# Turning the first graph layer's input by a DMA transpose instead of by TensorE

## The chip, the core and the metric

The kernel runs on one core of a Trainium2 chip. The metric is the device time of one launch in microseconds; smaller is better. Three runs of the kernel before took 1274.11 to 1276.84 us, with a median of 1276.51 us.

## What is computed

128 graphs of 64 nodes with 384 features (D) go through two blocks. In each, the input is normalised over the features, clipped at zero, worked on, and added back:

```python
h = jnp.maximum(_layernorm(x), 0.0)
x = x + attention(h, adj, Wq, bq, Wk, bk, Wv, bv, beta)      # 12 heads, masked by adj
h = jnp.maximum(_layernorm(x), 0.0)
x = x + digcn(h, adj, Wl, bl, Ws, bs, Wr, br, ln_w, ln_b)    # two graph layers, below
# one graph layer:
u = einsum('bid,bjd->bij', h, h) / sqrt(D); delta = softmax(u) * adj
attn = delta / (delta.sum(-1) + 1e-10)
ctx = (attn * upper) @ (h @ wl.T + bl) + diag(attn) * (h @ ws.T + bs) + (attn * lower) @ (h @ wr.T + br)
h = relu(layernorm(ctx) * g + beta)
```

All products are made of float16 halves: a number is split into a high half and the rest (hi and lo), and three of the four products are summed.

## The kernel before, in words

A unit is four graphs, that is 256 nodes in two tiles (t) of 128; there are 32 units. The work on a unit is spread over four iterations: in iteration i the attention layer (stage A) works on unit i, the first graph layer (E) on unit i-1, the second (F) on unit i-2, and the output of unit i-3 is finished. Iterations run from -2 to 34; those from 4 to 29 are one loop, the others are written out. Each engine has its instructions in one fixed order within an iteration (the functions named `body`, one for each engine), and they meet by semaphores alone. Every DMA is issued by SyncE's queue (SP), in its own order, so that an issue whose data is not ready holds up all issues behind it.

The matrix products want features on partitions, while normalising leaves nodes on partitions. So each stage's input is turned once, into `hT_A`, `hT_E` and `hT_F` (128 x 3 chunks x 2 halves x 256 nodes, float16). Stage A is normalised and split by ScalarE with nodes on partitions (`norm_split`, lines 616 to 627: for each tile the high half, then the full value), GpSimd subtracts to get the low half (line 918), and one DMA transpose on SP (line 348) turns both halves. Stages E and F are normalised by ScalarE into a float32 tile (`norm_apply`, line 613: z1 for E, c_E in place for F), turned by TensorE into PSUM (`transposes`, line 404; fills TE and TF), and split on the way out of PSUM: for E by ScalarE (`relu_hi`, line 633) and VectorE (`relu_lo`, line 955).

The orders around the change, in one iteration, are these.

- TensorE: queries and keys of A (line 412, fills QK); values of tile 0 (line 422, V 0); transposes of E (TE); V 1; transposes of F (TF); the first weighings of E (line 450, DE 0 and DE 1), which need `hT_E`; scores (line 503); similarities (line 437); the weighings of F; the attention matrix turned (line 469); probabilities by values (`attend`, line 525); the rest of E's weighings; the contexts (line 484).
- SP: load `x_res` of unit i (line 322, after z1 is read out of it); spread the queries into `qx_both` (four DMAs, line 332, after q_lo); load `x_ln` of unit i+2 (line 341); turn `h_nat` into `hT_A` (line 348); copy the values (line 357); write and reload rows; turn the probabilities (line 382).
- VectorE: q_lo and k_lo, the output, `relu_lo`, the rest of k_lo, the values' low halves, then the statistics of `x_ln` (line 944, into mv), then the weighings of E, the score sums and maxima.
- GpSimd: among others the inverse root for A (lines 801 to 812, after mv), the low halves of E's weighings (line 836), the scores less their maximum (843), the probabilities' low halves (851), the adjacency weights (821, 827), the low halves of F's weighings, `x_res` plus the attention's output (line 904), the inverse roots for E's input ("1"), for F's end ("F"), h_nat's low halves (918), and the inverse root for E's end ("E"). The last gives the shift with which ScalarE normalises c_E (line 613) ahead of TF.

PSUM has eight banks; `FILLS`, `BANKS` and `last_read` say which product goes into which bank and what must have read it before.

Of the kernel before, what the change touches and what calls it, by code (L numbers as in the profile page):

```python
# [33 lines left out]
T = 2  # L34
# [23 lines left out]
def wround(r, which):  # L58
# [9 lines left out]
FILLS = (  # L68
    [("QK", k) for k in range(3)] + [("V", 0), ("TE", 0), ("TE", 1), ("V", 1), ("TF", 0), ("TF", 1)]
    + [("DE", 0), ("DE", 1)] + [("S", k) for k in range(4)] + [("U", 0), ("DE", 2)] + [("DF", k) for k in range(6)]  # L70
    + [("DE", 3), ("A", 0), ("O", 0), ("O", 1), ("DE", 4), ("DE", 5), ("CF", 0), ("CF", 1), ("CE", 0), ("CE", 1)]
)
BANKS = {
    "QK": (0, 1, 2), "V": (3, 6), "TE": (4, 5), "TF": (7, 0), "DE": (1, 4, 0, 0, 5, 2), "S": (5, 2, 3, 6), "U": (7,),
    "DF": (1, 4, 5, 2, 3, 6), "A": (7,), "O": (1, 4), "CF": (3, 6), "CE": (4, 7),
}
PER = {}
for _fill in FILLS:
    PER[_fill[0]] = PER.get(_fill[0], 0) + 1

LAG = {"QK": 0, "V": 0, "S": 0, "O": 0,
       "TE": 1, "DE": 1, "CE": 1, "TF": 2, "DF": 2, "CF": 2,
       "U": 1, "A": 1}
# [7 lines left out]
    "x_in": 16, "xres_in": 16, "adj0_in": 32, "adjs_in": 16,  # L91
    "qx_moved": 16 * HC, "x1_saved": 16, "x1_back": 16, "v_dup": 64, "stored": 16, "hA_turned": 16, "p_turned": 32,

    "hA_hi": 2, "hA_full": 2, "z1": 2, "zE": 2, "q_hi": 6, "tE_hi": 2, "tF_hi": 3, "tF_full": 3, "v_hi": 2,
    "u_exp": 1, "d_hiE": 4, "d_hiF": 4,
    "attn": 1, "a_hi": 1, "exp0": 2, "p_hi": 2,

    "q_lo": 6, "tE_lo": 2, "v_lo": 2, "a_lo": 1, "d_fullE": 4, "d_fullF": 4, "hsE": 2, "hsF": 2,
    "u_max": 1, "u_nmax": 1, "diag_sum": 1, "easum": 1, "den": 1, "rden": 1, "diag": 1,
# [5 lines left out]

    "d_loE": 4, "d_loF": 4, "tF_lo": 3, "hA_lo": 2, "m": 1, "ea": 1,
    "shift0": 1, "shift1": 1, "shiftE": 1, "rstd0": 1, "rstd1": 1, "rstdE": 1, "rstdF": 1,
# [4 lines left out]
def build(nc, x, adj, weights, cols, rows, biases, beta, out):  # L112
    U = x.shape[0] // UG
    ctx = ExitStack()
    with ctx:
        def sb(name, shape, dt=F32):
            return ctx.enter_context(nc.sbuf_tensor(name, shape, dt))
# [43 lines left out]
        y = sb("y", [P, T, D])  # L161

        z1 = sb("z1", [P, T, D])

        adjs = sb("adjs", [P, 2 * T, N])
# [49 lines left out]
        def live(u):  # L215
            return not isinstance(u, int) or 0 <= u < U
# [15 lines left out]
        def due(name, u, k=None):  # L232
            return u * COUNTS[name] + (COUNTS[name] if k is None else k)
# [22 lines left out]
        def last_read(g, k):  # L256

            return {
                "QK": ("q_lo", 2 * k + 2), "V": ("v_lo", k + 1), "S": ("s_sum", k + 1),
                "O": ("o_ready", k + 1), "TF": ("tF_hi", 2 + k),  # L260
                "TE": ("tE_lo", k + 1),
                "U": ("u_exp", 1), "A": ("a_lo", 1),
                "D" + g[1:]: (("hs" + g[1:], k // 3 + 1) if k % 3 == 2
                              else ("d_full" + g[1:], 2 * (k // 3) + k % 3 + 1)),
                "C" + g[1:]: ("c_ready" + g[1:], k + 1),
            }[g]
# [17 lines left out]
        def _(sp):  # L284
            def x_rows(u):
                return x.rearrange("b n d -> (b n) d")[bass.ds(u * UN, UN), :].rearrange("(t p) d -> p t d", p=P)
# [30 lines left out]
            def body(i):  # L317
                uO, v = i - 3, i - 1
                if live(i) and live(i - 1):
                    sp.wait_ge(sem["x1_saved"], due("x1_saved", i - 1))  # L320
                    sp.wait_ge(sem["z1"], due("z1", i - 1))
                    sp.dma_start(x_res[:, :, :], x_rows(i)).then_inc(sem["xres_in"], 16)
                if live(i):
# [73 lines left out]
        def _(pe):  # L397
# [132 lines left out]
            def body(i):  # L530
# [67 lines left out]
        def _(act):  # L598
# [29 lines left out]

            def relu_hi(g, stage_, u, hi_name):

                for b, chunks in enumerate(((0, 1), (2,))):
                    act.wait_ge(filled[g], nth(g, u, b))
                    nc.scalar.activation(hT[stage_][:, chunks[0]:chunks[-1] + 1, 0, :],
                                         ps(g, b)[:, 0:len(chunks) * UN].rearrange("p (c n) -> p c n", n=UN),
                                         ACT.Relu).then_inc(sem[hi_name], 1)

# [70 lines left out]
            def body(i):  # L707
                u0, uE, uF, uO, v = i, i - 1, i - 2, i - 3, i - 1
                if live(uE):
                    norm_apply("1", uE, z1, x_res, "z1")  # L710
                if live(u0):
# [4 lines left out]
                if live(u0):  # L716
                    query_key_hi(u0, 2)
                    value_hi(u0, 0)
                if live(uE):
                    relu_hi("TE", "E", uE, "tE_hi")  # L720
                if live(uO):
# [46 lines left out]
        def _(pool):  # L768
# [62 lines left out]
            def weigh_lo(stage_, u, t, graphs=range(G)):  # L831

                of = t if stage_ == "E" else 1 - t
                for gr in graphs:
# [3 lines left out]
                        .then_inc(sem["d_lo" + stage_], 1)  # L838

            def subtract_max(u, t):  # L840
# [14 lines left out]
            def body(i):  # L855
# [52 lines left out]
                if live(u0):  # L908
                    inverse_root("1", u0)
                if live(uF):  # L910
                    inverse_root("F", uF)
                if live(i + 2):
                    for t in range(T):
                        pool.wait_ge(sem["hA_full"], due("hA_full", i + 2, t + 1))
                        pool.wait_ge(sem["hA_hi"], due("hA_hi", i + 2, t + 1))
                        if live(i + 1):
                            pool.wait_ge(sem["hA_turned"], due("hA_turned", i + 1))
                        nc.gpsimd.tensor_tensor(h_nat[:, :, 1, t, :], x_ln[:, t, :].rearrange("p (c d) -> p c d", c=C),
                                                h_nat[:, :, 0, t, :], ALU.subtract).then_inc(sem["hA_lo"], 1)
                if live(uE):  # L920
                    inverse_root("E", uE)

            iterations(pool, body)
# [3 lines left out]
        def _(dve):  # L927
# [11 lines left out]
            def norm_stats(which, u, src, source_ready):  # L939
# [10 lines left out]
            def relu_lo(g, stage_, u, hi_name, lo_name):  # L950

                for b, chunks in enumerate(((0, 1), (2,))):
                    dve.wait_ge(sem[hi_name], due(hi_name, u, b + 1))
                    span = slice(chunks[0], chunks[-1] + 1)
                    nc.vector.scalar_tensor_tensor(hT[stage_][:, span, 1, :],
                                                   ps(g, b)[:, 0:len(chunks) * UN].rearrange("p (c n) -> p c n", n=UN), 0.0,
                                                   hT[stage_][:, span, 0, :], ALU.max, ALU.subtract)\
                        .then_inc(sem[lo_name], 1)

# [117 lines left out]
            def body(i):  # L1077
# [4 lines left out]
                if live(uO):  # L1082
                    output(uO)
                if live(uE):
                    relu_lo("TE", "E", uE, "tE_hi", "tE_lo")
                if live(u0):
# [90 lines left out]
```

## Time and profile before

| what | value |
|---|---|
| median of three runs | 1276.51 us |
| the profiled execution | 1276.22 us, of which the span is 1274.4 us |
| TensorE busy | 1181.5 us, 93% of the span |
| GpSimd, VectorE, ScalarE busy | 967.8, 956.1, 732.7 us |
| the 16 DMA engines, mean busy share | 52% |
| mean granted TensorE clock | 0.974 |

Times in the rows below are in us from the start of the span, unless marked ns. "x54" is the number of instructions merged in a row, and what stands in brackets at the end of a row is the idle time ahead of it and what ended it. PE is TensorE, ACT ScalarE, DVE VectorE, POOL GpSimd; SPq is SyncE's queue of DMA issues, whose rows give the time of issuing, not of the transfer.

### The profile page before, as it was taken

To read this page: it belongs to the slowest core of one execution; us is meant where nothing else is said; L and a number is where in the kernel's file an instruction comes from. 1 tells how busy PE (TensorE), PEld (TensorE's weight loads), DVE (VectorE), ACT (ScalarE), POOL (GpSimd) and SP (SyncE) were. 2 spreads that over 40 slices of the span, in tenths; PEclk is the share of its full clock that TensorE was granted. 3 is DMA by queue.
4 is the path that set the end of the run, shared out by engine and by line. 5 is a ranking of instruction groups with operands and counts; after the bars stand their busy time and mean duration, and the time that the engine had idled before them with its cause. 6 is when DMAs were issued, how large, how long until landed. Compare 5 with 4: busy or idle time off the path is not lost.

```text
span 1274.4 us, 45805 instructions
## 1 busy us (share of the span) xinstructions
PE 1181.5 (93%) x17024; PEld 845.6 (66%) x17024; DVE 956.1 (75%) x2116; ACT 732.7 (57%) x1662; POOL 967.8 (76%) x1207
## 2 busy tenths in 40 slices
PE   1279999999999999999999999999999999999774
PEld 1257766777777676777777767777677777776543
DVE  4546877777788777778877877788787777877753
ACT  4344565666556556665565566655656666565432
POOL 3266788888887788888777888877778888777753
PEclk9689999999999999999999999999999999999987
DMA  7655654556554455555544555645445555544311
GB/s 212 146 109 118 119 114 116 132 132 141 129 134 108 107 130 132 132 141 125 132 109 111 131 132 128 145 120 124 109 116 128 131 141 137 127 102 96 93 30 40
DMA packets 343933, 154.94 MB, mean 122 GB/s; under 512 B 290640, under 2 KB 335568, under 8 KB 343888
## 3 DMA queue, kind: packets, MB, share of 16 engines
q1 hardware_dynamic: 343888, 154.33, 52.0%
q8 instruction: 30, 0.49, 0.2%
q14 instruction: 15, 0.12, 0.0%
HBM read 52.83 MB, written 25.17 MB: 61 GB/s over the span
## 4 chain that ended last, share of the span: by engine, by line
PE 88%; DVE 3%; DMA 2%; SPq 2%; POOL 2%; issue 1%; ACT 1%; POOLq 0%; DVEq 0%; ACTq 0%
PE bank L450 30%; PE bank L422 22%; PE bank L412 14%; PE bank L503 5%; PE bank L484 5%; PE bank L525 4%; PE bank L437 3%; PE bank L404 3%; PE bank L469 1%; SPq L298 1%; DMA x_ln<-x 1%; DMA pT<-p_nat 1%; DMA hT_A<-h_nat 1%; POOL p_nat L851 0%; POOL x_res L904 0%
## 5 line engine op out<-in xcount | busy, mean ns | idle before, releaser
L1014 DVE TENSOR_TENSOR d_full<-bank,bias_rows 128x384 f32<-128x384 f32 x256 | 139.4, 554 | 101.2 <-PE bank L450 100.6
L450 PE MATMUL bank<-w_hi,hT_E 128*64 128x384 f16 x1536 | 207.3, 331 | 8.4 <-DVE c_E L1014 5.9
L450 PE MATMUL bank<-w_hi,hT_F 128*64 128x384 f16 x1536 | 200.7, 330 | 0.0
L412 PE MATMUL bank<-hT_A,w_hi 128*128 128x256 f16 x1152 | 193.4, 275 | 0.0
L412 PE MATMUL bank<-hT_A,w_lo 128*128 128x256 f16 x576 | 158.9, 276 | 25.8 <-DMA hT_A<-h_nat 25.8
L836 POOL TENSOR_TENSOR d_half_E<-d_full,d_half_E 128x384 f16<-128x384 f32 x128 | 116.0, 917 | 47.5 <-ACT d_half_E L644 47.3
L644 ACT CAST d_half_E<-d_full 128x384 f16<-128x384 f32 x128 | 64.1, 512 | 136.6 <-DVE d_full L1014 136.6
L836 POOL TENSOR_TENSOR d_half_F<-d_full,d_half_F 128x384 f16<-128x384 f32 x128 | 117.9, 942 | 22.2 <-ACT d_half_F L644 22.2
L450 PE MATMUL bank<-w_lo,hT_E 128*64 128x384 f16 x768 | 131.1, 329 | 0.0
L450 PEld LDWEIGHTS bank<-w_hi,hT_E 128*64 128x64 f16 x1536 | 94.6, 111 | 52.9 <-issue 25.1
L450 PE MATMUL bank<-w_lo,hT_F 128*64 128x384 f16 x768 | 127.2, 328 | 0.5 <-issue 0.5
L450 PEld LDWEIGHTS bank<-w_hi,hT_F 128*64 128x64 f16 x1536 | 87.5, 110 | 54.9 <-issue 20.0
L412 PEld LDWEIGHTS bank<-hT_A,w_hi 128*128 128x128 f16 x1152 | 113.9, 99 | 13.7
L689 ACT ACTIVATE p_nat<-s 128x768 f16<-128x768 f32 x64 | 53.9, 843 | 111.2 <-POOL s L843 111.0
L851 POOL TENSOR_TENSOR p_nat<-s,p_nat 128x768 f16<-128x768 f32 x64 | 104.7, 1656 | 10.3 <-ACT s L691 10.0
L871 POOL TENSOR_TENSOR x_res<-x_res,param_rows 128x768 f32<-128x768 f32 x32 | 58.2, 1818 | 68.1 <-DVE y L1074 66.7
L422 PE MATMUL bank<-w_hi,hT_F 128*128 128x384 f16 x384 | 104.7, 328 | 0.0
L422 PE MATMUL bank<-w_hi,hT_E 128*128 128x384 f16 x384 | 104.7, 328 | 0.0
L422 PE MATMUL bank<-w_hi,hT_A 128*128 128x384 f16 x384 | 103.9, 326 | 0.0
L613 ACT ACTIVATE z<-x_res,shift,rstd 128x384 f32<-128x384 f32 x64 | 41.8, 700 | 102.1 <-POOL shift L812 102.1
L843 POOL TENSOR_TENSOR s<-s,s_max 128x768 f32<-128x768 f32 x64 | 94.5, 1478 | 5.7 <-DVE s_max L1039 3.0
L412 PEld LDWEIGHTS bank<-hT_A,w_lo 128*128 128x128 f16 x576 | 56.9, 99 | 41.6 <-issue 34.9
(129 smaller groups left out, 3220.6 us busy)
## 6 DMA issues: line engine op xcount, KB each, us to landing
v_dup<-v_both SPq DMA_DIRECT2D x128, 198.0 KB, 3.8
x_ln<-x SPq DMA_DIRECT2D x32, 384.0 KB, 3.6
x_res<-x SPq DMA_DIRECT2D x32, 384.0 KB, 3.1
qx_both<-q_both SPq DMA_DIRECT2D x128, 96.0 KB, 2.3
out<-x_res SPq DMA_DIRECT2D x32, 384.0 KB, 2.5
x_old<-out SPq DMA_DIRECT2D x32, 384.0 KB, 4.9
out<-y SPq DMA_DIRECT2D x32, 384.0 KB, 4.3
adj<-adj SPq DMA_DIRECT2D x64, 64.0 KB, 2.4
```

Source lines behind the costliest of these rows:

```text
L412: last = nc.tensor.matmul(out_ap, wh[:, w, c, m * P:(m + 1) * P], h_[:, c, hh, node0:node0 + nodes], start=(n == 0), stop=(n == 3 * C - 1))
L422: last = nc.tensor.matmul(out_ap, h_[:, c, hh, t * P:(t + 1) * P], wh[:, w, c, :], start=(n == 0), stop=(n == 3 * C - 1))
L450: last = nc.tensor.matmul(out[side * N:(side + 1) * N, 0:D], h_[:, c, hh, at], wh[:, wround(r, which), c, :], start=(n == 0), stop=(n == 3 ...
L484: last = nc.tensor.matmul(ps(g, t)[own, 0:D], aT[:, ah, slot + t, own], d_half[stage_][:, t, gr, dh, :], start=(n == 0), stop=(n == 2))
L503: last = nc.tensor.matmul(dst, qx[qh][:, c * UG + graph, slot:slot + 2, :].rearrange("p h q -> p (h q)"), k_half[kh][:, c, graph * N:(grap ...
L644: nc.scalar.copy(d_half[stage_][:, t, gr, 0, :], d_full[:, of, gr, :])\
L689: nc.scalar.activation(p_nat[:, t, :, 0:4:3, :], s[:, t, :, :].rearrange("p a (g k) -> p a g k", g=G), ACT.Exp).then_inc(sem["p_hi"], 1)
L836: nc.gpsimd.tensor_tensor(d_half[stage_][:, t, gr, 1, :], d_full[:, of, gr, :], d_half[stage_][:, t, gr, 0, :], ALU.subtract)\
L843: nc.gpsimd.tensor_tensor(rows_of, rows_of, s_max[:, t, :].unsqueeze(2).to_broadcast([P, PAIRS * G, N]), ALU.subtract).then_inc(sem["s_sub ...
L851: nc.gpsimd.tensor_tensor(p_nat[:, t, :, 1:3, :], s[:, t, :, :].rearrange("p a (g k) -> p a g k", g=G), p_nat[:, t, :, 0:4:3, :], ALU.subt ...
L871: nc.gpsimd.tensor_tensor(x_res[:, :, :], x_res[:, :, :], param_rows[:, 0:1, :].to_broadcast([P, T, D]), ALU.add)\
L1014: nc.vector.tensor_tensor(dst, ps(g, 3 * t + which)[:, 0:D], bias_rows[:, r, which // 2, :], ALU.add)\
```

## The change

Stage E's input is now made as stage A's is. ScalarE writes the high half and the full value with nodes on partitions (`relu_split`, four instructions in place of the two of `norm_apply` and the two of `relu_hi`), GpSimd subtracts (`first_layer_lo`, two instructions), and SP issues a DMA transpose of the new tile `z_nat` into `hT_E`, between the load of `x_res` and the spreading of the queries. TensorE's six transposes of E, `relu_hi` and `relu_lo` are gone. TensorE does TF ahead of V 1 now. GpSimd's subtractions for `h_nat` are put apart: tile 0 ahead of the first low half of E's second tile, tile 1 at the end of the iteration.

```diff
 SP, body(i):
+                if live(uE):
+                    ...
+                    sp.wait_ge(sem["z_hi"], due("z_hi", uE))
+                    sp.wait_ge(sem["z_lo"], due("z_lo", uE))
+                    sp.dma_start_transpose(hT["E"]..., z_nat...).then_inc(sem["hE_turned"], 16)
                 if live(i):
                     sp.wait_ge(sem["q_lo"], due("q_lo", i, 3))
 TensorE, body(i):
                     values(i, 0)
-                if live(uE):
-                    pe.wait_ge(sem["z1"], due("z1", uE))
-                    transposes(i, "TE", "E", z1, uE)
-                if live(u0):
-                    values(i, 1)
                 if live(uF):
                     pe.wait_ge(sem["zE"], due("zE", uF))
                     transposes(i, "TF", "F", c_s["E"], uF)
+                if live(u0):
+                    values(i, 1)
                 if live(uE):
-                    pe.wait_ge(sem["tE_lo"], due("tE_lo", uE))
+                    pe.wait_ge(sem["hE_turned"], due("hE_turned", uE))
                     weigh_sides(i, "DE", "E", 0, 0, range(G))
 ScalarE:
+            def relu_split(u):
+                ...
+                for t in range(T):
+                    nc.scalar.activation(z_nat[:, :, 0, t, :], x_res[:, t, :]..., ACT.Relu, ...).then_inc(sem["z_hi"], 1)
+                    nc.scalar.activation(z1[:, t, :], x_res[:, t, :], ACT.Relu, ...).then_inc(sem["z_full"], 1)
 ScalarE, body(i):
-                    norm_apply("1", uE, z1, x_res, "z1")
+                    relu_split(uE)
...
-                    relu_hi("TE", "E", uE, "tE_hi")
 GpSimd:
+            def first_layer_lo(u, t):
+                pool.wait_ge(sem["z_full"], due("z_full", u, t + 1))
+                pool.wait_ge(sem["z_hi"], due("z_hi", u, t + 1))
+                ...
+                nc.gpsimd.tensor_tensor(z_nat[:, :, 1, t, :], z1[:, t, :]..., z_nat[:, :, 0, t, :], ALU.subtract)
 GpSimd, body(i):
                     weigh_lo("F", uF, 1)
+                if live(i + 2):
+                    attention_input_lo(i + 2, 0)
                     weigh_lo("E", uE, 1, (0,))
...
                     inverse_root("1", u0)
+                    first_layer_lo(u0, 0)
                     inverse_root("F", uF)
+                    first_layer_lo(u0, 1)
+                    inverse_root("E", uE)
-                if live(i + 2):
-                    ... (both tiles of h_nat)
+                    attention_input_lo(i + 2, 1)
-                    inverse_root("E", uE)
 VectorE, body(i):
-                    relu_lo("TE", "E", uE, "tE_hi", "tE_lo")
```

## Rows read from the trace of the kernel before

**Rows 1.** The page: busy time; and TensorE's waits within 170 to 1196 us.

```profile
PE 1181.5 (93%) x17024; PEld 845.6 (66%) x17024; DVE 956.1 (75%) x2116; ACT 732.7 (57%) x1662; POOL 967.8 (76%) x1207
...
PE bank L450 <- issue: 1.4, 5, 0.5
```

**Rows 2.** The chain that ended last: start, us, what; three iterations' starts, one TE and TF.

```profile
178.78 6.00 PE bank L412 x54
...
654.30 6.00 PE bank L412 x54
...
661.76 0.66 PE bank L404 x6
...
663.88 0.66 PE bank L404 x6
...
1130.33 6.00 PE bank L412 x54
```

**Rows 3.** SP's issues in one iteration, in order of time: start, us, what.

```profile
656.36 0.38 SPq L322 DMA_DIRECT2D x_res<-x  x1
659.98 2.79 SPq L332 DMA_DIRECT2D qx_both<-q_both  x4
663.09 0.39 SPq L341 DMA_DIRECT2D x_ln<-x  x1
663.97 2.10 SPq L348 DMA_TRANSPOSE hT_A<-h_nat  x1
...
676.40 3.28 SPq L382 DMA_TRANSPOSE pT<-p_nat  x2
```

**Rows 4.** VectorE in the same iteration: the statistics of x_ln.

```profile
666.51 1.02 DVE L944 BATCH_NORM_STATS2 stats<-x_ln 128x6 f32<-128x384 f32 x2 [0.60 <-DMA x_ln<-x]
667.63 0.25 DVE L948 BATCH_NORM_AGGREGATE mv<-stats 128x2 f32<-128x6 f32 x2
```

**Rows 5.** GpSimd in the same iteration.

```profile
656.12 0.23 POOL L801 TENSOR_SCALAR ve_F<-mv_F 128x2 f32<-128x2 f32 x1 [1.29 <-DVE mv_F L948]
...
657.11 1.78 POOL L918 TENSOR_TENSOR h_nat<-x_ln,h_nat 128x384 f16<-128x384 f32 x2
...
668.12 0.23 POOL L801 TENSOR_SCALAR ve<-mv 128x2 f32<-128x2 f32 x1
...
682.61 1.91 POOL L836 TENSOR_TENSOR d_half_F<-d_full,d_half_F 128x384 f16<-128x384 f32 x2 [0.33 <-ACT d_half_F L644]
685.89 0.92 POOL L836 TENSOR_TENSOR d_half_E<-d_full,d_half_E 128x384 f16<-128x384 f32 x1 [1.37 <-ACT d_half_E L644]
686.77 1.96 POOL L904 TENSOR_TENSOR x_res<-hT_full,x_res 128x384 f32<-128x384 f32 x2
...
691.12 0.20 POOL L812 TENSOR_TENSOR shift<-neg_mean,rstd 128x2 f32<-128x2 f32 x1
```

**Rows 6.** ScalarE in the same iteration: z, c_E, and the first and last of norm_split.

```profile
654.87 1.31 ACT L613 ACTIVATE z<-x_res,shift,rstd 128x384 f32<-128x384 f32 x2 [2.98 <-POOL shift L812]
...
660.25 1.31 ACT L613 ACTIVATE c_E<-c_E,shift_E,rstd_E 128x384 f32<-128x384 f32 x2 [1.03 <-POOL shift_E L812]
...
678.10 0.72 ACT L623 ACTIVATE h_nat<-x_ln,shift,rstd 128x384 f16<-128x384 f32 x1
...
679.90 0.70 ACT L626 ACTIVATE x_ln<-x_ln,shift,rstd 128x384 f32<-128x384 f32 x1
```

**Rows 7.** The two DMA transposes by line: time of issuing, ns, min/median/max.

```profile
L348 SPq DMA_TRANSPOSE hT_A<-h_nat x32: 1331/2092/3137, 18.9 to 1140.0; - x32
...
L382 SPq DMA_TRANSPOSE pT<-p_nat x64: 1282/1452/2571, 56.1 to 1190.7; - x64
```

**Rows 8.** DMA issues: count, KB each, median us from issue to landing.

```profile
x_ln<-x SPq DMA_DIRECT2D x32, 384.0 KB, 3.6
...
pT<-p_nat SPq DMA_TRANSPOSE x64, 3.9
...
hT_A<-h_nat SPq DMA_TRANSPOSE x32, 4.4
```

More of the change, by code:

```diff
@@ L68 @@
 FILLS = (
-    [("QK", k) for k in range(3)] + [("V", 0), ("TE", 0), ("TE", 1), ("V", 1), ("TF", 0), ("TF", 1)]
+    [("QK", k) for k in range(3)] + [("V", 0), ("TF", 0), ("TF", 1), ("V", 1)]
     + [("DE", 0), ("DE", 1)] + [("S", k) for k in range(4)] + [("U", 0), ("DE", 2)] + [("DF", k) for k in range(6)]
@@ L73 @@
 BANKS = {
-    "QK": (0, 1, 2), "V": (3, 6), "TE": (4, 5), "TF": (7, 0), "DE": (1, 4, 0, 0, 5, 2), "S": (5, 2, 3, 6), "U": (7,),
+    "QK": (0, 1, 2), "V": (3, 6), "TF": (7, 0), "DE": (1, 4, 0, 0, 5, 2), "S": (5, 2, 3, 6), "U": (7,),
     "DF": (1, 4, 5, 2, 3, 6), "A": (7,), "O": (1, 4), "CF": (3, 6), "CE": (4, 7),
@@ L81 @@
 LAG = {"QK": 0, "V": 0, "S": 0, "O": 0,
-       "TE": 1, "DE": 1, "CE": 1, "TF": 2, "DF": 2, "CF": 2,
+       "DE": 1, "CE": 1, "TF": 2, "DF": 2, "CF": 2,
        "U": 1, "A": 1}
@@ L91 @@
     "x_in": 16, "xres_in": 16, "adj0_in": 32, "adjs_in": 16,
-    "qx_moved": 16 * HC, "x1_saved": 16, "x1_back": 16, "v_dup": 64, "stored": 16, "hA_turned": 16, "p_turned": 32,
-    "hA_hi": 2, "hA_full": 2, "z1": 2, "zE": 2, "q_hi": 6, "tE_hi": 2, "tF_hi": 3, "tF_full": 3, "v_hi": 2,
+    "qx_moved": 16 * HC, "x1_saved": 16, "x1_back": 16, "v_dup": 64, "stored": 16, "hA_turned": 16, "hE_turned": 16, "p_turned": 32,
+    "hA_hi": 2, "hA_full": 2, "z_hi": 2, "z_full": 2, "zE": 2, "q_hi": 6, "tF_hi": 3, "tF_full": 3, "v_hi": 2,
     "u_exp": 1, "d_hiE": 4, "d_hiF": 4,
     "attn": 1, "a_hi": 1, "exp0": 2, "p_hi": 2,
-    "q_lo": 6, "tE_lo": 2, "v_lo": 2, "a_lo": 1, "d_fullE": 4, "d_fullF": 4, "hsE": 2, "hsF": 2,
+    "q_lo": 6, "v_lo": 2, "a_lo": 1, "d_fullE": 4, "d_fullF": 4, "hsE": 2, "hsF": 2,
     "u_max": 1, "u_nmax": 1, "diag_sum": 1, "easum": 1, "den": 1, "rden": 1, "diag": 1,
@@ L104 @@
     "ve0": 1, "ve1": 1, "veE": 1, "veF": 1,
-    "d_loE": 4, "d_loF": 4, "tF_lo": 3, "hA_lo": 2, "m": 1, "ea": 1,
+    "d_loE": 4, "d_loF": 4, "tF_lo": 3, "hA_lo": 2, "z_lo": 2, "m": 1, "ea": 1,
     "shift0": 1, "shift1": 1, "shiftE": 1, "rstd0": 1, "rstd1": 1, "rstdE": 1, "rstdF": 1,
@@ L163, in build @@
         z1 = sb("z1", [P, T, D])
+        z_nat = sb("z_nat", [P, C, 2, T, P], F16)
         adjs = sb("adjs", [P, 2 * T, N])
@@ L317, in body @@
             def body(i):
-                uO, v = i - 3, i - 1
+                uE, uO, v = i - 1, i - 3, i - 1
                 if live(i) and live(i - 1):
                     sp.wait_ge(sem["x1_saved"], due("x1_saved", i - 1))
-                    sp.wait_ge(sem["z1"], due("z1", i - 1))
+                    sp.wait_ge(sem["z_hi"], due("z_hi", i - 1))
+                    sp.wait_ge(sem["z_full"], due("z_full", i - 1))
                     sp.dma_start(x_res[:, :, :], x_rows(i)).then_inc(sem["xres_in"], 16)
+                if live(uE):
+                    if live(uE - 1):
+                        sp.wait_ge(filled["DE"], nth("DE", uE - 1, 5))
+                    sp.wait_ge(sem["z_hi"], due("z_hi", uE))
+                    sp.wait_ge(sem["z_lo"], due("z_lo", uE))
+                    sp.nop(nofuse=True)
+                    sp.dma_start_transpose(hT["E"][:, :, :, :].rearrange("p c x (t n) -> p (c x t) n", t=T),
+                                           z_nat[:, :, :, :, :].rearrange("p c x t d -> p (c x t d)"))\
+                      .then_inc(sem["hE_turned"], 16)
                 if live(i):
@@ L627, in norm_split @@
                                          scale=rstd["0"][:, t:t + 1]).then_inc(sem["hA_full"], 1)
[L629 to L635, printed above, removed]
+            def relu_split(u):
+                act.wait_ge(sem["shift1"], due("shift1", u))
+                act.wait_ge(sem["rstd1"], due("rstd1", u))
+                if live(u - 1):
+                    act.wait_ge(sem["hE_turned"], due("hE_turned", u - 1))
+                    act.wait_ge(sem["z_lo"], due("z_lo", u - 1))
+                for t in range(T):
+                    nc.scalar.activation(z_nat[:, :, 0, t, :], x_res[:, t, :].rearrange("p (c d) -> p c d", c=C), ACT.Relu,
+                                         bias=shift["1"][:, t:t + 1], scale=rstd["1"][:, t:t + 1])\
+                        .then_inc(sem["z_hi"], 1)
+                    nc.scalar.activation(z1[:, t, :], x_res[:, t, :], ACT.Relu, bias=shift["1"][:, t:t + 1],
+                                         scale=rstd["1"][:, t:t + 1]).then_inc(sem["z_full"], 1)
             def weigh_hi(stage_, u, t):
@@ L718, in body @@
                     value_hi(u0, 0)
-                if live(uE):
-                    relu_hi("TE", "E", uE, "tE_hi")
                 if live(uO):
@@ L838, in weigh_lo, with attention_input_lo @@
                         .then_inc(sem["d_lo" + stage_], 1)
+            def attention_input_lo(u, t):
+                pool.wait_ge(sem["hA_full"], due("hA_full", u, t + 1))
+                pool.wait_ge(sem["hA_hi"], due("hA_hi", u, t + 1))
+                if live(u - 1):
+                    pool.wait_ge(sem["hA_turned"], due("hA_turned", u - 1))
+                nc.gpsimd.tensor_tensor(h_nat[:, :, 1, t, :], x_ln[:, t, :].rearrange("p (c d) -> p c d", c=C),
+                                        h_nat[:, :, 0, t, :], ALU.subtract).then_inc(sem["hA_lo"], 1)
+            def first_layer_lo(u, t):
+                pool.wait_ge(sem["z_full"], due("z_full", u, t + 1))
+                pool.wait_ge(sem["z_hi"], due("z_hi", u, t + 1))
+                if live(u - 1):
+                    pool.wait_ge(sem["hE_turned"], due("hE_turned", u - 1))
+                nc.gpsimd.tensor_tensor(z_nat[:, :, 1, t, :], z1[:, t, :].rearrange("p (c d) -> p c d", c=C),
+                                        z_nat[:, :, 0, t, :], ALU.subtract).then_inc(sem["z_lo"], 1)
             def subtract_max(u, t):
@@ L909, in body @@
                     inverse_root("1", u0)
+                    first_layer_lo(u0, 0)
                 if live(uF):
                     inverse_root("F", uF)
-                if live(i + 2):
[L913 to L919, printed above, removed]
+                if live(u0):
+                    first_layer_lo(u0, 1)
                 if live(uE):
                     inverse_root("E", uE)
+                if live(i + 2):
+                    attention_input_lo(i + 2, 1)
             iterations(pool, body)
@@ L948, in norm_stats @@
                     nc.vector.bn_aggr(mv[which][:, t, :], stats[which][:, t, :]).then_inc(sem["mv" + which], 1)
[L950 to L958, printed above, removed]
             def similarity_max(v):
```

2 lines of the change are left out of this document (removed).

## The prediction

> **What bounds the kernel now.** I read the page's busy times first: TensorE is busy for 93% of the span, GpSimd for 76% [rows 1]. An average can hide a stage, so the next view was the chain that ended last, cut to a few iterations, and then TensorE's waits in the steady part. From 170 to 1196 us TensorE waited 1.4 us in all [rows 1], and the chain there is TensorE alone, piece after piece. The first piece of an iteration (queries and keys, line 412) starts at 178.78 us in iteration 4 and at 1130.33 in iteration 30 [rows 2]: 951.55 / 26 = 36.60 us for one iteration. So the kernel is bound by TensorE's work, and whatever leaves TensorE shortens the iteration, as long as nothing else needs more than the new 36.60 - 0.66 = 35.94 us. That second question decides this case. For it I read the order of time of SP, VectorE, GpSimd and ScalarE over one iteration, that of 654.30 us, and looked for closed rings: paths that start at an instruction of one iteration and end at the same instruction of the next. The longest ring sets the period.
>
> **What is removed from TensorE.** The six transposes of z are one chain piece of 0.66 us (at 661.76, and that of F at 663.88 is as long [rows 2]); there are 32 units, so 32 x 0.66 = 21.1 us at most. `relu_hi` and `relu_lo` go from ScalarE and VectorE; neither bounds anything there, and I give them nothing.
>
> **What is added, and where it stands in line.** ScalarE does four instructions on x_res in place of two: as `norm_split` does, at (679.90 - 678.10) / 3 = 0.60 us apart, the last lasting 0.70 [rows 6]. So the full value of tile 0 is there 1.30 us after the start, that of tile 1 after 2.50. GpSimd does the same subtraction as for h_nat, 1.78 / 2 = 0.89 us each [rows 5], the first after tile 0, the second behind the inverse root of F, which takes 657.11 - 656.12 = 0.99 us. GpSimd starts about 0.2 us after what it waited for (mv ready at 667.63 + 0.25 = 667.88 [rows 4], GpSimd at 668.12 [rows 5]: 0.24). From the start of z to both low halves: 1.30 + 0.2 + 0.89 + 0.99 + 0.89 = 4.27 us. The bounds are 4.07 (no such 0.2) and 4.47 (another 0.2 at the second subtraction).
>
> Only then can SP issue the new transpose, and behind it on SP's queue stand the four issues that spread the queries, the load of x_ln for unit i+2, and all else. Before, SP went from the x_res load (ending 656.36 + 0.38 = 656.74) to the query issues at 659.98 [rows 3]: it idled 3.24 us for q_lo, which comes from TensorE's products. That idle time is all the cover the new work has. The issue itself holds SP: hT_A's, of the same size (12 blocks of 128 x 128) and 0.88 us behind a 384 KB load, has a median of 2.09 us, pT's, of 12 blocks with little ahead of them, 1.45; the shortest of hT_A's is 1.33 [rows 7]. The new one stands some 1.8 us behind such a load, between the two; I take 1.8.
>
> **The ring that this closes.** x_ln's statistics are the first thing VectorE does after the values' low halves, and everything that GpSimd does in the middle of the iteration stands behind the inverse root made from them, down to x_res, z and the new subtraction of the same iteration:
>
> - from mv (667.88 [rows 4]) to the next start of z (shift at 691.12 + 0.20, then 0.03: 691.35 [rows 5]) 23.47 us, in which GpSimd idles once for TensorE's sake, 1.37 us ahead of 685.89. Into this gap goes one of the moved subtractions (0.89): F's low halves end at 684.52, so it ends at 685.41, and if TensorE has room by then, which it has when it no longer is the bound, E's low half starts at 685.45 and not at 685.89. I take 23.47 - 0.44 = 23.03; bounds 22.99 and 23.47.
> - z to the low halves: 4.27.
> - SP sees it, 0.1; issue of the transpose, 1.8; next wait, 0.1; four query issues, 2.79; to the x_ln issue 663.09 - 662.77 = 0.32 [rows 3].
> - x_ln until VectorE starts: 666.51 - 663.09 = 3.42 here [rows 3, 4], 3.6 as the median of all landings [rows 8]. I take 3.6.
> - statistics until mv: 667.88 - 666.51 = 1.37 [rows 4].
>
> Sum: 23.03 + 4.27 + 0.1 + 1.8 + 0.1 + 2.79 + 0.32 + 3.6 + 1.37 = 37.38 us. The same ring before was 23.47 + 1.31 for z [rows 6] + 0.2 + 0.38 for x_res + 0.1 + 2.79 + 0.32 + 3.42 + 1.37 = 33.36, that is 36.60 less SP's 3.24 of waiting, so the terms close. The change adds some 4 us to a ring that had 3.2 us to spare, in a kernel whose other bound sinks to 35.94.
>
> So the ring takes over, and TensorE waits 37.38 - 35.94 = 1.4 us in each iteration. Where: TF now stands 663.88 - 661.76 = 2.12 us earlier in TensorE's order [rows 2], and c_E is normalised from a shift that GpSimd makes behind the new subtractions; and the attention matrix comes from GpSimd's late chain. I expect TensorE to wait for ScalarE's c_E at line 404 and for ScalarE's attention matrix at line 469.
>
> The x_ln load is issued in iterations 2 to 29 within this ring: 27 periods, 27 x (37.38 - 36.60) = +21.1 us. At the start the x_ln load of iteration 1 comes about 2 us later, and as much is given back behind the last load; in the last full iteration the shift of c_E comes about 0.8 us later with nothing to hide it. I add 1. The profiled execution took 1276.2 us (its span 1274.4), 0.3 below the median of the runs shown: 1276.5 + 22 = 1298 us.
>
> With the bounds: short issue and response 36.49 (22.99 + 4.07 + 0.1 + 1.33 + 0.1 + 2.79 + 0.32 + 3.42 + 1.37), so 27 x -0.11 + 1 = -2, 1274 us; long ones 38.31 (23.47 + 4.47 + 0.1 + 2.09 + 0.1 + 2.79 + 0.32 + 3.6 + 1.37), so 27 x 1.71 + 1 = +47, 1324 us.
>
> **The transpose itself.** pT's 12 blocks land 3.9 us after their issue, hT_A's 12 after 4.4 [rows 8], so hT_E should be there 0.1 + 4.4 us behind the low halves. In the old rhythm that is 654.87 + 4.27 + 4.5 = 663.64 [rows 6], while TensorE gets to DE without the transposes at 663.88 [rows 2]: 0.2 us to spare, so nothing in the sum. The Trainium skill, page VectorE: DVE Perf Modes, section The three transpose paths, speaks against the change: it prices a 128 x 128 block at 390 ns on TensorE and 1309 ns by DMA, and its Rules for kernel authors say to use TensorE if the result may land in PSUM. By that, with the 12 blocks one after another, an estimate from the page is 15.7 us for the transfer, DE 11 us late in each iteration, and some 1570 us in all. The rows contradict the sum of single blocks (3.9 us for 12), and I give that way 0.01.
>
> **Rivals.**
>
> *TensorE stays the bound (faster).* For it: TensorE has no wait in the steady part now, and each piece of the ring is off its path today. Then an iteration takes 35.94 us plus a wait at TF: c_E is ready at 660.25 + 1.31 = 661.56 [rows 6], GpSimd's last inverse root starts about 0.3 us later than now, so 661.9, against TF's new place at 661.76, where TE stands now [rows 2]: 0.1 to 0.3 us. That gives 28 x (0.66 - 0.2) = 13 us less, 1264 us. Against it: the ring would have to be over 1.2 us shorter than its sum. Chance 0.12.
>
> *No difference.* The ring comes out at 36.5 to 36.7, which short issues (1.33) and the shorter x_ln time together would do: 1274 to 1279 us, the 0.2% that a measurement of this kernel can tell from nothing. Chance 0.08.
>
> *The turned input is late itself (slower, another place).* From the end of `attend` to DE TensorE has the path of z and the transpose beside it, with 0.2 us to spare. Were the landing 6.7 us (behind the x_res load's packets), 2.1 us would be missing: a period of 35.94 + 2.1 = 38.0 and 1276 + 27 x 1.4 = 1314 us, with TensorE waiting at line 450 for hT_E. It decides over the ring from a landing of 6.0 us on; hT_A, in like company, takes 4.4 [rows 8]. Chance 0.06.
>
> The ring as summed: 0.73. So slower 0.80 (0.73 + 0.06 + 0.01), the same 0.08, faster 0.12. The range from 1268 to 1318 us leaves out the upper end of the ring's bounds and most of the faster case.
>
> **What the profile after would show.** Right: on SP the query issues follow the new transpose at once, without the 3.2 us for q_lo; VectorE's wait for x_ln grows from 0.60 to 2 us or more in each iteration, and GpSimd's for mv with it; the pieces of line 412 lie 37.4 us apart; TensorE waits at lines 404 and 469. Wrong in the ring: pieces 36.6 us apart or less, and SP still waiting for q_lo. Wrong in the transpose: waits of line 450 for the DMA into hT_E. Wrong in the removal: a group of line 404 reading z.

## The result, and the profile after

The changed kernel takes 1303.78 us in the median of four runs (1302.1 to 1305.79); the kernel before, run beside it, 1275.7. The ratio is 1.0223, with a 95% interval from 1.0211 to 1.0236: 28 us slower, where 1298 us (a ratio of 1.017) was forecast. The profiled execution took 1302.1 us with a span of 1300.4, 26.0 more than the span before.

First the page's busy times and its line for SP's DMA queue (packets, MB, busy share of the 16 DMA engines), of the kernel after:

```profile
PE 1174.5 (90%) x16832; PEld 811.3 (62%) x16832; DVE 951.6 (73%) x2052; ACT 742.3 (57%) x1662; POOL 1043.3 (80%) x1271
...
q1 hardware_dynamic: 394064, 166.91, 56.0%
```

TensorE has 192 matmuls fewer (six in each of 32 units), so the transposes are gone. GpSimd is busy for 75 us more than in [rows 1], of which the 64 new subtractions, at 0.9 us, are 58. No engine is full, and TensorE's share sank from 93% to 90%. What holds it up stands in its waits between 200 and 1180 us (us in total, times, longest), where before it waited 1.4 us from 170 to 1196 [rows 1]:

```profile
PE bank L415 <- ACT c_E L621: 20.5, 26, 0.8
PE bank L480 <- ACT attn L684: 6.6, 21, 0.5
```

Those are the two places that the prediction named (lines 404 and 469 of the kernel before are 415 and 480 now). They tell where TensorE notices that something is late, and not what makes it late. For that, the ring is followed through one iteration of the kernel after. SP's queue of issues, in order of time (start, duration):

```profile
678.32 0.41 SPq L352 DMA_DIRECT2D x_ln<-x  x1
...
709.25 0.38 SPq L324 DMA_DIRECT2D x_res<-x  x1
710.84 1.64 SPq L331 DMA_TRANSPOSE hT_E<-z_nat  x1
712.77 2.83 SPq L343 DMA_DIRECT2D qx_both<-q_both  x4
715.92 0.41 SPq L352 DMA_DIRECT2D x_ln<-x  x1
```

VectorE's statistics of x_ln, at both ends of that stretch (in brackets the idle time ahead, and what ended it):

```profile
682.08 1.02 DVE L971 BATCH_NORM_STATS2 stats<-x_ln 128x6 f32<-128x384 f32 x2 [2.40 <-DMA x_ln<-x]
683.21 0.25 DVE L975 BATCH_NORM_AGGREGATE mv<-stats 128x2 f32<-128x6 f32 x2
...
719.81 1.02 DVE L971 BATCH_NORM_STATS2 stats<-x_ln 128x6 f32<-128x384 f32 x2 [2.65 <-DMA x_ln<-x]
```

GpSimd between them, from the inverse root that these statistics feed to the second new subtraction:

```profile
683.62 0.23 POOL L813 TENSOR_SCALAR ve<-mv 128x2 f32<-128x2 f32 x1 [0.93 <-DVE mv L975]
...
706.11 0.20 POOL L824 TENSOR_TENSOR shift<-neg_mean,rstd 128x2 f32<-128x2 f32 x1
707.91 0.92 POOL L865 TENSOR_TENSOR z_nat<-z,z_nat 128x384 f16<-128x384 f32 x1 [1.60 <-ACT z L648]
...
709.78 0.92 POOL L865 TENSOR_TENSOR z_nat<-z,z_nat 128x384 f16<-128x384 f32 x1
```

ScalarE's first instruction on x_res, released by that shift:

```profile
706.52 0.71 ACT L645 ACTIVATE z_nat<-x_res,shift,rstd 128x384 f16<-128x384 f32 x1 [3.70 <-POOL shift L824]
```

The reader is to see a closed circle with no slack in it: x_ln is issued at 678.32 and VectorE is already waiting; mv is there at 683.46; z starts at 706.52; the low halves end at 710.70; SP, which was waiting for them, issues the transpose at 710.84, the queries right behind it, and x_ln again at 715.92, 37.60 us after the last time. Before, SP idled 3.24 us ahead of the queries [rows 3] and VectorE waited 0.60 for x_ln [rows 4]; now the first is gone and the second has become 2.4 to 2.65. From the x_ln issue of iteration 2 (at 114.48 us; before, at 113.65) to the last one, of iteration 29 (1127.57; 1102.54), are 27 periods, of 37.52 us in the mean where there were 36.63. That is 24.2 us; 0.8 more lie ahead of it, and the rest, 1.0, behind it.

The transpose itself is quick. Its tile's view of after (issue duration in ns: least, median, greatest; then the time from issue to landing):

```profile
L331 SPq DMA_TRANSPOSE hT_E<-z_nat x32: 1311/1480/2025, 72.4 to 1232.1; - x32
...
DMA to landing us min/median/max: 3.6/3.8/4.8
```

### The profile page after: what moved, and what is told of

Same layout as the page of the kernel before. It is cut to its first block and busy times, and to the rows that moved or that the text cites. A ratio compares the mean times of both kernels' runs of the same rounds, so it can differ in the third digit from the quotient of the medians.

```text
span 1300.4 us, 45527 instructions
## 1 busy us (share of the span) xinstructions
PE 1174.5 (90%) x16832; PEld 811.3 (62%) x16832; DVE 951.6 (73%) x2052; ACT 742.3 (57%) x1662; POOL 1043.3 (80%) x1271
## 5 line engine op out<-in xcount | busy, mean ns | idle before, releaser
L461 PEld LDWEIGHTS bank<-w_hi,hT_E 128*64 128x64 f16 x1536 | 88.8, 112 | 59.5 <-issue 25.1
L423 PEld LDWEIGHTS bank<-hT_A,w_hi 128*128 128x128 f16 x1152 | 113.9, 99 | 13.9
L645 ACT ACTIVATE z_nat<-x_res,shift,rstd 128x384 f16<-128x384 f32 x64 | 44.8, 699 | 122.3 <-POOL shift L824 122.3
L865 POOL TENSOR_TENSOR z_nat<-z,z_nat 128x384 f16<-128x384 f32 x64 | 58.6, 916 | 50.6 <-ACT z L648 50.6
L971 DVE BATCH_NORM_STATS2 stats<-x_ln 128x6 f32<-128x384 f32 x64 | 32.6, 552 | 89.7 <-DMA x_ln<-x 89.7
```

The source lines that it names most:

```text
L423: last = nc.tensor.matmul(out_ap, wh[:, w, c, m * P:(m + 1) * P], h_[:, c, hh, node0:node0 + nodes], start=(n == 0), stop=(n == 3 * C - 1))
L461: last = nc.tensor.matmul(out[side * N:(side + 1) * N, 0:D], h_[:, c, hh, at], wh[:, wround(r, which), c, :], start=(n == 0), stop=(n == 3 ...
L645: nc.scalar.activation(z_nat[:, :, 0, t, :], x_res[:, t, :].rearrange("p (c d) -> p c d", c=C), ACT.Relu, bias=shift["1"][:, t:t + 1], sca ...
L865: nc.gpsimd.tensor_tensor(z_nat[:, :, 1, t, :], z1[:, t, :].rearrange("p (c d) -> p c d", c=C), z_nat[:, :, 0, t, :], ALU.subtract).then_i ...
L971: nc.vector.bn_stats(stats[which][:, t, :], src[:, t, :]).then_inc(sem["stats" + which], 1)
```

## Experiments

The theory: the new transpose lengthens a closed ring through SP's queue, x_ln, VectorE and GpSimd by more than that ring had to spare, and TensorE follows the ring. Rivals: TensorE waits for c_E because TF was moved ahead in its order, or because GpSimd has more to do; the turned input is itself late; a DMA transpose costs a fixed price wherever it stands. In what follows the period is the mean distance of the x_ln issues over 27 iterations, in the profiled execution; it is 36.63 before and 37.52 after.

**Is it the wait with the largest total?** In the kernel after, TF goes behind V 1 again, as before the change (the list `FILLS` follows it):

```diff
                 if live(u0):
                     values(i, 0)
+                if live(u0):
+                    values(i, 1)
                 if live(uF):
                     pe.wait_ge(sem["zE"], due("zE", uF))
                     transposes(i, "TF", "F", c_s["E"], uF)
-                if live(u0):
-                    values(i, 1)
```

> The changed kernel, with TensorE's transposes of F put back behind the values of tile 1, where they stood before. The trace of the changed kernel shows TensorE waiting at line 415 for ScalarE's c_E, 0.79 us in an iteration, its largest wait. Theory (the ring over SP's queue, x_ln, mv, GpSimd and z sets the period, 37.6 us, and TensorE only waits wherever its slack falls): the wait at line 415 goes or shrinks and the same time turns up elsewhere (line 480 for attn, line 461); period 37.6, total 1300 to 1306 us. Rival (the wait for c_E at TF's new place is the cost): the wait goes and 0.7 to 0.8 us x 28 = 20 us with it, 1280 to 1285 us.

1302.46 us, ratio to the kernel before 1.0214 [1.0194, 1.0233], period 37.53. TensorE's waits of this run, 200 to 1180 us:

```profile
PE bank L480 <- ACT attn L684: 28.9, 26, 1.5
...
PE bank L461 <- DMA hT_E<-z_nat: 0.6, 2, 0.3
```

The wait for c_E, the largest of after, is gone altogether, and the time is the same within the intervals: it is now spent at the attention matrix. The wait for c_E was a symptom, and that rival falls. That hT_E itself is late falls too (0.6 us in all).

**Is it the transpose's transfer?** The kernel before, plus a DMA transpose of as many blocks on SP ahead of the queries, of a tile of zeros that nobody reads. It waits for z alone, which SP waits for anyway:

```diff
+                if live(i - 1):
+                    sp.wait_ge(sem["z1"], due("z1", i - 1))
...
+                    sp.dma_start_transpose(d_T[:, :, :, :].rearrange("p c x (t n) -> p (c x t) n", t=T),
+                                           d_nat[:, :, :, :, :].rearrange("p c x t d -> p (c x t d)"))\
+                      .then_inc(sem["d_turned"], 16)
                 if live(i):
                     sp.wait_ge(sem["q_lo"], due("q_lo", i, 3))
```

> The kernel before, with one more DMA transpose in each iteration, of the same size as the new one, of a tile of zeros into a tile that nothing reads, on SP between the load of x_res and the query issues; it waits only for z, which is there by then. Theory (ring): SP idles there for 3.2 us, the issue takes 1.5 to 2.1 us and 0.3 us of waits, so x_ln is not later and the total stays at 1274 to 1278 us. Rival (the transfer itself costs: 2.1 us more of all 16 DMA engines in an iteration, later landings): 1285 us or more.

1274.72 us, ratio 0.9999 [0.9990, 1.0009], period 36.61. SP in this run:

```profile
658.36 0.38 SPq L325 DMA_DIRECT2D x_res<-x  x1
658.99 1.48 SPq L332 DMA_TRANSPOSE d_T<-d_nat  x1
662.00 2.82 SPq L344 DMA_DIRECT2D qx_both<-q_both  x4
```

The transpose ends at 660.47, and SP still waits 1.5 us for the queries. In a queue with slack it is free. The same transpose in the kernel after, where no slack is left (behind the new one):

> The changed kernel, with a second DMA transpose of the same size (zeros into a tile that nothing reads) on SP straight behind the first, ahead of the query issues. Theory (ring): every us of SP's queue there is a us of the period: 1.64 us of issue and 0.29 us of wait more, period 37.6 + 1.9 = 39.5, 27 x 1.9 = 51 us: 1345 to 1360 us. Rival (the waits of TensorE are set by GpSimd or by c_E, not by SP's queue): 1302 to 1312 us.

1367.93 us, ratio 1.0716 [1.0685, 1.0748], period 39.80: 64 us more for what cost nothing before. SP and GpSimd in this run:

```profile
673.74 1.48 SPq L334 DMA_TRANSPOSE hT_E<-z_nat  x1
675.46 1.57 SPq L343 DMA_TRANSPOSE d_T<-d_nat  x1
677.30 2.81 SPq L355 DMA_DIRECT2D qx_both<-q_both  x4
...
706.53 0.91 POOL L862 TENSOR_TENSOR d_half_E<-d_full,d_half_E 128x384 f16<-128x384 f32 x1 [0.61 <-ACT d_half_E L671]
```

The size missed the expectation, upwards. On SP the queries start 2.08 us behind the first transpose's end, where it was 0.29: 1.8 us, with the second issue and the gap ahead of it. The period grew by 2.28. The other 0.5 lies in GpSimd's part of the ring: TensorE is now so late (47.4 us of waits for the attention matrix) that GpSimd waits 0.61 us for what comes of TensorE's products. Such a wait stood in [rows 5] too, and the change had taken it out. In return a wait of 0.23 us for mv, right ahead of the inverse root that leads to z, is gone; from the start of `x_res` plus the attention's output (line 934 in after, 948 here) to that inverse root GpSimd takes 3.57 us here and 3.07 in after.

**What does cutting the ring give?** The load of x_ln needs only that its tile has been read. In this kernel it is the first thing in SP's iteration and so no longer queues behind the wait for the low halves; GpSimd's last reading of the tile before, tile 1 of h_nat's low half, moves up behind the inverse root of "1".

```diff
                 uE, uO, v = i - 1, i - 3, i - 1
+                if live(i + 2) and not is_first(i + 2):
+                    sp.wait_ge(sem["hA_lo"], due("hA_lo", i + 1))
+                    sp.dma_start(x_ln[:, :, :], x_rows(i + 2)).then_inc(sem["x_in"], 16)
...
-                if live(i + 2) and not is_first(i + 2):
-                    sp.wait_ge(sem["hA_lo"], due("hA_lo", i + 1))
-                    sp.dma_start(x_ln[:, :, :], x_rows(i + 2)).then_inc(sem["x_in"], 16)
...
                     inverse_root("1", u0)
+                if live(i + 2):
+                    attention_input_lo(i + 2, 1)
+                if live(u0):
                     first_layer_lo(u0, 0)
...
-                if live(i + 2):
-                    attention_input_lo(i + 2, 1)
```

> The changed kernel with the ring cut: the load of x_ln is the first issue of SP's iteration, ahead of the x_res load and the new transpose, which is possible because GpSimd makes the second low half of h_nat straight behind the inverse root for z, in the 1.59 us in which it waits for ScalarE's z. Theory (ring): x_ln is early, its statistics wait for nothing, and the period falls to TensorE's 35.94 us and what it waits for c_E at TF's early place (0.2 to 0.7 us): 36.1 to 36.6, total 1262 to 1276 us. Rival (GpSimd's added work and the longer way of z set the period, wherever x_ln stands): 1295 to 1306 us.

1265.85 us, ratio 0.9921 [0.9902, 0.9940], period 36.50. One load, put elsewhere together with the subtraction that it waits for, turns 2.2% slower into 0.8% faster. The wait at c_E is the only one left in the steady part:

```profile
PE bank L415 <- ACT c_E L621: 13.4, 27, 0.5
```

Here, with the ring cut, the place of TF matters. With the order of TensorE put back as in the first experiment:

> The ring cut as in the run before it, and TensorE's transposes of F back behind the values of tile 1. Theory: with the ring gone TensorE's waits decide, so the same edit that changed nothing in the changed kernel (1302.5 against 1303.8 us) now takes the wait for c_E away: 35.95 to 36.2, total 1256 to 1266 us, faster than the kernel before and than the run with the ring cut alone. Rival (the edit of TensorE's order is worth nothing anywhere): the same as the run before it.

1253.57 us, ratio 0.9836 [0.9816, 0.9857], period 36.07: 22 us faster than the kernel before, and a little below what was expected. Of this run, SP:

```profile
676.30 0.39 SPq L322 DMA_DIRECT2D x_ln<-x  x1
...
679.78 1.58 SPq L334 DMA_TRANSPOSE hT_E<-z_nat  x1
```

and VectorE, whose row has no bracket any more:

```profile
685.30 1.01 DVE L972 BATCH_NORM_STATS2 stats<-x_ln 128x6 f32<-128x384 f32 x2
```

The load is 9 us ahead of its reader. GpSimd has nearly as much to do as in after (1032.6 us busy, below, against 1043.3), so the rival that its added work is the limit falls as well. That the new order of GpSimd alone might have done it was tried too, with the load left where the change has it:

> The changed kernel with GpSimd's order of e5 (the second low half of h_nat straight behind the inverse root for z) but the load of x_ln where the change has it. Theory: x_ln still stands behind the new transpose and the query issues on SP, so the ring is whole: 1298 to 1306 us. Rival (GpSimd's order, not the place of the load, made e5 fast): 1264 to 1275 us.

1303.34 us, ratio 1.0212 [1.0188, 1.0236]: nothing. The load's place is what counts; GpSimd's order lets the load go there. The load alone, without that order, was not run.

**How much of that gain is the change's?** The kernel before with the same early load and the same order on GpSimd, turning on TensorE:

> The kernel before with the same edit that cut the ring in the changed kernel: the load of x_ln as SP's first issue of the iteration, and GpSimd's low halves of h_nat put apart as in e5. Theory: the steady iterations of the kernel before are bound by TensorE's 36.6 us, so the edit is worth nothing there; it can only help in the start, where x_ln stands in the chain of the first iterations: 1264 to 1276 us, and the difference to e6 is what the change itself is worth once the ring is cut, 28 x 0.66 = 18 us or a little less. Rival (the early load is what made e6 fast, not the change): 1250 to 1258 us.

1262.64 us, ratio 0.9903 [0.9887, 0.9920], period 36.47: 12 us faster than before, with nothing taken off TensorE, and 1.4 us below the range that was expected. Most of it is the start: TensorE begins iteration 2 (line 412) at 95.36 us instead of 105.39, and that is 10.0 of the 13.9 us between the two spans. Nearly all the rest is a shorter steady period, where nothing had been expected; what shortened it was not followed. TensorE's wait for the first probabilities, 0 to 115 us, of the kernel before and then of this run:

```profile
PE bank L525 <- DMA pT<-p_nat: 22.8, 2, 21.8
```

```profile
PE bank L525 <- DMA pT<-p_nat: 16.6, 2, 15.8
```

x_ln of the third unit was issued at 41.71 us in the kernel before, behind nine loads of weights, and at 31.45 here. So the early load pays before the change too: it makes more than half of the 22 us. The change, once its ring is cut, is worth the difference between the two versions: ratios of 0.9903 and 0.9836, that is 0.67% (by the two intervals, some 0.4 to 0.9%) or 8.5 us, about half of what was expected. It takes the order of TensorE put back as well: the early load with the change's own order (0.9921) is no faster than the early load without the change. The page's busy times say where the other half went. Of this run (turning on TensorE, early load) and then of the one above with the change (early load, TF behind V 1):

```profile
PE 1179.2 (94%) x17024; PEld 836.5 (66%) x17024; DVE 956.1 (76%) x2116; ACT 740.3 (59%) x1662; POOL 972.5 (77%) x1207
```

```profile
PE 1158.3 (93%) x16832; PEld 821.7 (66%) x16832; DVE 941.4 (75%) x2052; ACT 736.3 (59%) x1662; POOL 1032.6 (83%) x1271
```

TensorE's work fell by 20.9 us, or 0.65 in each unit. The span fell by 11.3 only (1260.5 to 1249.2), so 9.6 us came back as idle time: 2.1 in the first 100 us, 2.5 up to 200, 3.4 from there to 1100 (most of it, 2.8, is waiting for k_lo), and 1.7 at the end.

The cut version was loaded with the unread transpose as well, which stands between the new one and the queries:

> The kernel of e6 (ring cut, transposes of F back) with the second, unread DMA transpose of e4 behind the new one. In the changed kernel it cost 64 us, in the kernel before nothing. Theory: with the ring cut SP's queue only has to be in time for the scores; the query issues end 1.9 us later, the last would land near 687.7 where TensorE starts the scores at 687.25 (e6's times), so 0 to 0.6 us an iteration: 1254 to 1272 us. Rival (each issue on SP is a cost by itself): 1305 us or more.

1276.46 us, ratio 1.0015 [1.0001, 1.0028], period 36.75. The expectation was missed by 4 us at its upper end. The added transpose costs 23 us here, where it cost 64 in after and nothing in before. TensorE's waits, 200 to 1180 us:

```profile
PE bank L527 <- DVE d_full L1046: 9.7, 12, 0.9
PE bank L527 <- DMA qx_both<-q_both: 7.3, 13, 0.7
```

Line 527 is that of the scores in this run. The view puts 13 of their waits down to the spread queries and 12 to VectorE's `d_full`. Yet in all 25 the scores start 1.88 to 1.95 us behind the end of the last query issue, whichever name is given, while in the version without the unread transpose, where they do not wait, this distance is 2.55 to 3.17. And the bank that they go to was last filled by DE 4 of the iteration before (`FILLS`, `BANKS`) and read long ago: for the scores that start at 704.33 us, at 687.59. So it is the queries each time. SP's queue has a second path behind the queries, then, with a slack of its own; two issues of a transpose are more than it has. The period gives 27 x 0.68 = 18 us of the 23, the start 4.8 (the same x_ln issue stands at 103.03 instead of 98.24).

**Two attempts to shorten the ring's terms.** Both tiles' low halves ahead of the inverse root of F on GpSimd, in the kernel after:

```diff
                     first_layer_lo(u0, 0)
+                    first_layer_lo(u0, 1)
                 if live(uF):
                     inverse_root("F", uF)
-                if live(u0):
-                    first_layer_lo(u0, 1)
```

> The changed kernel, with GpSimd's second subtraction for z straight behind the first, and the inverse root of F behind both. Theory (ring): the low halves are ready 4.18 - 3.5 = 0.6 to 0.7 us earlier behind the start of z (bounded by ScalarE's last full value at 2.50, 0.2 of response and 0.9 of work), so the period falls by as much, 27 x 0.65 = 17 us: 1284 to 1290 us. Rival (GpSimd's added work is the cost, by its amount): the same work in another order, 1302 to 1306 us. Rival (the wait for c_E is the cost): c_E comes 0.2 to 0.3 us later, 1308 to 1312 us.

1298.92 us, ratio 1.0188 [1.0171, 1.0205], period 37.34: a miss, 5 us gained of the 14 to 20 expected. SP in this run:

```profile
671.80 0.38 SPq L324 DMA_DIRECT2D x_res<-x  x1
672.72 2.24 SPq L331 DMA_TRANSPOSE hT_E<-z_nat  x1
675.24 2.81 SPq L343 DMA_DIRECT2D qx_both<-q_both  x4
```

The transpose is issued 0.92 us behind the load of x_res instead of 1.6, but holds SP for 2.24 us instead of 1.64 (medians 2.05 and 1.48). It ends 3.16 us behind the load's start, where it ended 3.23 behind it in the iteration of after shown above. So the queries start hardly earlier. To get away from the load, the transpose was then put ahead of it, in this version:

> The changed kernel with both subtractions for z ahead of the inverse root of F (as e2), and on SP the new transpose ahead of the load of x_res. In e2 the low halves came 0.65 us earlier, but the issue of the transpose took 2.2 us and not 1.5 to 1.6, and ended 3.1 us behind the issue of the load ahead of it in both kernels. Theory (the issue of a transpose is held until the load ahead of it has drained): without that load ahead the issue takes 1.3 to 1.5 us, the load adds 0.38 + 0.1 to the queue, net 0.2 to 0.4 us less per iteration than e2: 1288 to 1295 us, and the rows show 1.3 to 1.5 us. Rival (the issue takes longer for another reason): 2.1 us again and 1299 to 1310 us.

1311.07 us, ratio 1.0286 [1.0266, 1.0306], period 37.80: worse than after, though the term in dispute did what was expected. SP in this run:

```profile
676.69 1.49 SPq L326 DMA_TRANSPOSE hT_E<-z_nat  x1
678.53 0.59 SPq L333 DMA_DIRECT2D x_res<-x  x1
679.42 3.03 SPq L343 DMA_DIRECT2D qx_both<-q_both  x4
682.77 0.40 SPq L352 DMA_DIRECT2D x_ln<-x  x1
```

VectorE behind it:

```profile
686.72 1.02 DVE L970 BATCH_NORM_STATS2 stats<-x_ln 128x6 f32<-128x384 f32 x2 [2.95 <-DMA x_ln<-x]
```

and GpSimd:

```profile
682.38 1.81 POOL L899 TENSOR_TENSOR x_res<-x_res,param_rows 128x768 f32<-128x768 f32 x1 [2.20 <-DMA x_res<-x]
```

The issue is short (1.43 to 1.51 in all iterations). But the load of x_res, which in after is issued while SP waits anyway, now lies inside the ring: 0.35 + 0.59 + 0.30 us between the transpose and the queries, where the gap was 0.29. The queries and x_ln take 0.2 us longer each. GpSimd waits for x_res as well, but in this iteration it still has 0.40 us to wait for mv afterwards, so that the wait for x_res adds nothing to the ring.

Last, the version with the ring cut and TF behind V 1, with both low halves early:

> As the run before it, with both subtractions for z ahead of the inverse root of F. Theory: the turned input lands 0.0 to 0.6 us earlier, which only matters if TensorE waits for it at line 461; 1255 to 1264 us, the same as the run before it within 3 us. Rival (the transposed input's landing is the next bound): 5 to 15 us less.

1252.63 us, ratio 0.9826 [0.9808, 0.9844], period 36.01: as the version without it, within their intervals. Where the ring doesn't bind, its terms are worth nothing. These two are the best versions found, 1.6 to 1.7% faster than the kernel before.

## Why the prediction was right, and where its numbers were off

The direction, the cause and the two places of TensorE's waits were as forecast, and the time lay within the range, 5.8 us from the value named. The steps one by one:

- **The removal.** TensorE's work fell as said: 0.66 us forecast, 0.65 measured between two versions in which it is the bound. The page of after hides this: it shows 1174.5 us of busy time, 16.2 more than the version with the ring cut, for the same 16832 instructions. The ends of matmuls are modelled in the profile, and part of the waiting seems to count as busy; that was not followed further. TensorE's visible waits, 27.1 us or about 1.0 in an iteration, are likewise less than the 37.52 - 35.94 = 1.6 that the bound leaves.
- **The ring's sum.** 37.38 us forecast, 37.60 in the iteration shown and 37.52 in the mean. From mv to z 23.06 (23.03 forecast, the moved subtraction and the vanished wait of 1.37 included); z to the low halves 4.18 (4.27); until SP sees it 0.14 (0.1); the issue 1.64, median 1.48 (1.8); the gap ahead of the queries 0.29 (0.1); the queries 2.83 (2.79); 0.32 (0.32); x_ln until the statistics 3.76, in the next iteration 3.89 (3.6); mv 1.38 (1.37). The step that missed is the x_ln landing together with SP's gap: 0.16 and 0.19 too low. That the sum came out so close owes something to luck: the issue, taken 0.16 too high here and 0.32 by its median, made up for about half of that or nearly all of it. The landing had been taken as the median over all loads; from the issue in this place to the statistics the steady iterations have a median of 3.73 us, and had 3.57 before, and why it grew is not shown. The prediction's sum for the ring before, 33.36, counts 0.1 of waiting ahead of the queries twice, as that lies in the 3.24 too; and the iteration that it reads takes 691.35 - 654.87 = 36.48 us from z to z, not 36.60. Neither changes the forecast.
- **From period to time.** 27 periods were right. The period before, 36.60 by one pair of rows, is 36.63 by the x_ln issues, and with the difference of 0.90 instead of 0.78 the 21.1 us became 24.2. The ends cost 1.8 and not 1. That makes the 26.0 between the two profiled executions. The medians lie 28.1 apart, since these executions are 1.7 below the one median and 0.5 above the other. TensorE's own iterations lie 37.43 us apart in the steady part, where 37.4 was forecast.
- **The turned input.** It lands in 3.8 us, not the 4.4 taken from hT_A, and TensorE doesn't wait for it. By the Trainium skill, page VectorE: DVE Perf Modes, section The three transpose paths, 12 blocks one after another would be 15.7 us, an estimate from its 1309 ns; the trace doesn't agree with that sum of single blocks, with 3.8 for all 12.
- **Rivals.** That TensorE stays the bound became true only with x_ln out of the ring. The prediction's 1264 us for it counted TensorE's 0.66 less a wait for c_E; the version with the early load and the change's own order took 1265.85, but that the two numbers agree is luck: its gain is no larger than that of the early load alone, which the prediction hadn't seen.

What stays open: in the version with the unread transpose in after, the granted TensorE clock was 0.96 from 200 to 1100 us, where after had 1.00. How much of GpSimd's added 0.5 us comes from that, and how much from the lateness of the ring, wasn't separated. Nor was it followed what shortened the steady period when the early load went into the kernel before.

## What to carry to other kernels

Before putting a new wait on a queue that works in order, list what stands behind it and follow each of these around to the wait itself: if the way closes in the next iteration, its sum is a lower bound of the period, however idle each engine looks. The same transpose cost 0, 23 and 64 us in three kernels, by the slack of the queue that it joined; and the load that needs nothing of the new wait belongs ahead of it, which here was worth more than the transposes. TensorE's largest wait shows where lateness arrives: taking that wait away moved 20 us of it to the next place and changed nothing.

## What was not expected of the hardware

How long the issue of a DMA transpose holds SP varies with a 384 KB load ahead of it. In the iterations from 200 to 1150 us, starting 1.6 us behind the start of such a load it took 1.48 to 1.65 us (after); 0.92 us behind it 1.88 to 2.28 (both low halves early, in after); and with no load right ahead of it 1.47 to 1.51 (the transpose ahead of x_res). Between the first two, starting earlier hence gave hardly any earlier end: the medians are 3.08 and 3.03 us behind the load's start. The distance alone doesn't settle it, though: 0.6 us behind a load (the unread transpose in before) the issue took anything from 1.45 to 2.24 us, and some ended 2.1 us behind the load's start. So the theory that the issue is held until the load has drained is not shown. The Trainium skill, page Perfetto Trace Analysis, section DMA Instruction — HWDGE (DVE, Sync), says that such an issue contains a wait for a lock and the making of the descriptors, and that the DMA engines' moving of the data lies outside what the profiler records of it; that fits an issue of 1.5 us with a landing of 3.8, but no run here shows which of the two parts grew.
